# Output projections of a two-layer decoder: the inverted softmax sums are spread over a head's rows by DMA in place of TensorE

## The edit

In the kernel after, the phase has no spreading products, no 0/1 matrix and no PSUM tiles for them. GpSimd loads the sums of each sequence on 128 partitions (four pieces of each head's row), VectorE inverts the four sequences one at a time, GpSimd stores each, and then loads each back in four DMAs that repeat every head's row of 512 inverses over the 16 partitions of its features: 16 DMAs of 128 rows of 2 KB. VectorE multiplies the raw tile with this tile in SBUF. The low part of the weights (proj0) moves from GpSimd to VectorE, and VectorE's program has no loop any more.

```diff
@@ -1593,7 +1593,7 @@
     return prepare
 
 
-def out_proj_phase(nc, name, attnT, w_T, x_in, x_out, exact, rms, xn_out=None, sums=None, inverses=None, spread_dram=None):
+def out_proj_phase(nc, name, attnT, w_T, x_in, x_out, exact, rms, xn_out=None, sums=None, inverses=None):
 
 
 
@@ -1611,12 +1611,11 @@
         w_lo = None if exact else sb("w_lo", [P, KD, D], F32R)
         ones = sb("ones", [P, 2])
         if H:
-            sums_sb = sb("sums_sb", [B * H, S])
-            inv_sb = sb("inv_sb", [B * H, S])
-            inv_head = sb("inv_head", [H, B, S])
-            spread = sb("spread", [H, D])
+            PER = P // H
+            sums_sb = sb("sums_sb", [P, B, S // PER])
+            inv_sb = sb("inv_sb", [P, B, S // PER])
+            inv = sb("inv", [P, B, KD, S])
             raw = [sb(f"raw{p}", [P, KD, P]) for p in range(NS)]
-            factor_ps = [ps(f"factor_ps{p}", [P, KD, P]) for p in range(2)]
         at = [sb(f"at{p}", [P, KD, P]) for p in range(NS)]
         a_hi = [sb(f"a_hi{p}", [P, KD, P], F32R) for p in range(NS)]
         a_lo = [sb(f"a_lo{p}", [P, KD, P], F32R) for p in range(NS)]
@@ -1637,11 +1636,10 @@
         w_in = sem("w_in")
         w_ready = sem("w_ready")
         ones_set = sem("ones_set")
-        sums_in = sem("sums_in")
+        sums_in = [sem(f"sums_in{b}") for b in range(B)]
         inv_ready = sem("inv_ready")
-        inv_stored = sem("inv_stored")
-        inv_in = sem("inv_in")
-        factor_ready = sem("factor_ready")
+        inv_stored = [sem(f"inv_stored{b}") for b in range(B)]
+        inv_in = [sem(f"inv_in{b}") for b in range(B)]
         at_ready = sem("at_ready")
         at_loaded = [sem(f"at_loaded{p}") for p in range(NS)]
         x_loaded = [sem(f"x_loaded{p}") for p in range(NS)]
@@ -1667,15 +1665,7 @@
 
         @block.sync
         def _(sp):
-            if H:
-                sp.dma_start(sums_sb[:, :], sums.rearrange("b h t -> (b h) t")).then_inc(sums_in, 16)
             sp.dma_start(w_raw[:, :, :], w_T).then_inc(w_in, 16)
-            if H:
-                sp.dma_start(spread[:, :], spread_dram).then_inc(inv_in, 16)
-                sp.wait_ge(inv_ready, 1)
-                sp.dma_start(inverses.rearrange("b h t -> (b h) t"), inv_sb[:, :]).then_inc(inv_stored, 16)
-                sp.wait_ge(inv_stored, 16)
-                sp.dma_start(inv_head[:, :, :], inverses.rearrange("b h t -> h b t")).then_inc(inv_in, 16)
 
             def step(st):
                 if st.live(0):
@@ -1744,9 +1734,18 @@
         @block.gpsimd
         def _(pool):
             pool.memset(ones[:, :], 1.0).then_inc(ones_set, 1)
-            if not exact:
-                pool.wait_ge(w_ready, 1)
-                pool.tensor_tensor(w_lo[:, :, :], w_raw[:, :, :], w_hi[:, :, :].bitcast(F32), ALU.subtract).then_inc(w_ready, 1)
+            if H:
+                for b in range(B):
+                    pool.dma_start(sums_sb[:, b, :], sums[b].rearrange("h (a j) -> (h a) j", a=PER)).then_inc(sums_in[b], 16)
+                for b in range(B):
+                    pool.wait_ge(inv_ready, b + 1)
+                    pool.dma_start(inverses[b].rearrange("h (a j) -> (h a) j", a=PER), inv_sb[:, b, :]).then_inc(inv_stored[b], 16)
+                for b in range(B):
+                    pool.wait_ge(inv_stored[b], 16)
+                    for c in range(KD):
+                        heads = inverses[b, c * H // KD:(c + 1) * H // KD, :]
+                        pool.dma_start(inv[:, b, c, :],
+                                       heads.rearrange("h (o t) -> h o t", o=1).to_broadcast([H // KD, D // H, S])).then_inc(inv_in[b], 16)
 
             def step(st):
                 if st.live(0):
@@ -1761,18 +1760,8 @@
         def _(pe):
             pe.wait_ge(w_ready, 1 if exact else 2)
             pe.wait_ge(ones_set, 1)
-            if H:
-                pe.wait_ge(inv_in, 32)
-
-            def step(st):
-                if H and st.live(0):
-                    t, f = st.item(0), st.slot(0, 2)
-                    if st.reused(0, 2):
-                        pe.wait_ge(at_ready, t - 1)
-                    for c in range(KD):
-                        mm = pe.matmul(factor_ps[f][:, c, :], spread[:, c * P:(c + 1) * P],
-                                       inv_head[:, :, :].rearrange("h b t -> h (b t)")[:, bass.ds(t * P, P)], start=True, stop=True)
-                    mm.then_inc(factor_ready, 1)
+
+            def step(st):
                 if st.live(1):
                     t, p = st.item(1), st.slot(1)
                     pe.wait_ge(lo_ready, t + 1)
@@ -1794,19 +1783,24 @@
         @block.vector
         def _(dve):
             if H:
-                dve.wait_ge(sums_in, 16)
-                dve.reciprocal(inv_sb[:, :], sums_sb[:, :]).then_inc(inv_ready, 1)
+                for b in range(B):
+                    dve.wait_ge(sums_in[b], 16)
+                    dve.reciprocal(inv_sb[:, b, :], sums_sb[:, b, :]).then_inc(inv_ready, 1)
+            if not exact:
+                dve.wait_ge(w_ready, 1)
+                dve.tensor_tensor(w_lo[:, :, :], w_raw[:, :, :], w_hi[:, :, :].bitcast(F32), ALU.subtract).then_inc(w_ready, 1)
 
             def step(st):
                 if H and st.live(0):
-                    t, p, f = st.item(0), st.slot(0), st.slot(0, 2)
+                    t, p = st.item(0), st.slot(0)
                     dve.wait_ge(at_loaded[p], 16 * st.uses(0))
                     if st.reused(0):
                         dve.wait_ge(lo_ready, t - NS + 1)
                         if rms:
                             dve.wait_ge(squares_ready, t - NS + 1)
-                    dve.wait_ge(factor_ready, t + 1)
-                    dve.tensor_tensor(at[p][:, :, :], raw[p][:, :, :], factor_ps[f][:, :, :], ALU.mult).then_inc(at_ready, 1)
+                    b, cols = t // NTB, slice(t % NTB * P, t % NTB * P + P)
+                    dve.wait_ge(inv_in[b], 16 * KD)
+                    dve.tensor_tensor(at[p][:, :, :], raw[p][:, :, :], inv[:, b, :, cols], ALU.mult).then_inc(at_ready, 1)
                 if st.live(1):
                     t, p = st.item(1), st.slot(1)
                     dve.wait_ge(y_ready, t + 1)
@@ -1848,7 +1842,7 @@
                     if st.reused(4):
                         dve.wait_ge(xn_stored[p], 32 * (st.uses(4) - 1))
                     dve.tensor_tensor(xn_lo[p][:, :], xn[p][:, :], xn_hi[p][:, :].bitcast(F32), ALU.subtract).then_inc(xn_lo_ready, 1)
-            pipeline(dve, NT, DEPTH, step, NS)
+            unrolled(dve, NT, DEPTH, step, NS)
 
 
 TernarySteps = namedtuple("TernarySteps", "steps start_sync load_next start_scalar sync copy_back scalar bank_free tensor vector")
@@ -3361,7 +3355,7 @@
     qkv_phase(nc, "qkv0", x, w_qkv0, cos0, sin0, ident, 8, qT, kT, v, q_order="hlh", k_order="hhl")
     paired_attention_phase(nc, "attn0", qT, kT, v, attnT, sums, ident, context_split(ctx_rows, *ctx_split))
     out_proj_phase(nc, "proj0", attnT, w_out0, x, x1, False, False, xn_out=xn_split,
-                   sums=sums, inverses=inverses, spread_dram=head_spread0)
+                   sums=sums, inverses=inverses)
     cross_phase(nc, "cross0", xn_split, ctx_split, ctx_slices, x1, x2, scratch("cross_inv", [T // 64, S]), ident, gamma)
     mixture(nc, "ffn0", MIX0, x2, x3, router0, lower8, None, steps0, before, token, fill0, ident, w_up0, w_down0, True,
             last_job=ternary_job(w_rows1, w_qkv1, w_proj1, ident))
@@ -3369,7 +3363,7 @@
 
     qkv_phase(nc, "qkv1", x3, w_qkv1, cos1, sin1, ident, 16, qT, kT, v, gain)
     causal_attention_phase(nc, "attn1", qT, kT, v, attnT, sums, ident, causal)
-    out_proj_phase(nc, "proj1", attnT, w_proj1, x3, x4, True, True, sums=sums, inverses=inverses, spread_dram=head_spread0)
+    out_proj_phase(nc, "proj1", attnT, w_proj1, x3, x4, True, True, sums=sums, inverses=inverses)
     memory_phase(nc, "memory1", x4, x5, ctx_chunks, ctx_rows, ctx_mask, ident)
     mixture(nc, "ffn1", MIX1, x5, out, router1, lower16, bias1, steps1, before, token, fill1, ident, w_up1, w_down1, False)
```

## The program it belongs to

```python
def attention(x, Wq, Wk, Wv, Wo):            # x: 4 x 512 x 512, layer 0 has 32 heads of 16
    ...
    scores = jnp.einsum('bkgqd,bkld->bkgql', qg, k) * SCALE
    attn = jax.nn.softmax(scores, axis=-1)
    out = jnp.einsum('bkgql,bkld->bkgqd', attn, v)
    ...
    return jnp.einsum('bsd,ed->bse', out, Wo)
...
x = x + attention(layernorm(x), ...)         # then x + cross attention, x + experts
...                                          # layer 1: 16 heads of 32, causal,
x = x + ternary_linear(rms_norm(y), w_proj)  # y: the attention's output
```

## The kernel as it stood

| what | value |
|---|---|
| three runs | 2741.57, 2747.46, 2748.35 us; median 2747.46 |
| profiled execution | 2739.86 us, its span 2738.3 us |
| PE, DVE, ACT, POOL busy | 81%, 64%, 45%, 44% of the span |
| proj0: first DMA, first y product, last DMA issue | 578.21, 595.13, 678.14 us |
| proj0: adds of y, first to last of 16 | 600.7 to 669.8 us |
| proj0: add of y of one tile; low part of the tile two further on | at 642.70; at 647.23 for 1.26 us |
| proj1: first DMA, first sums-of-squares product, last add of y | 1971.56, 1988.14, 2054.1 us |
| granted PE clock, 578 to 595, 595 to 605, 605 to 615 | 0.50, 0.69, 1.00 |
| DMA busy in the same stretches, and from 625 to 640 | 0.67, 0.24, 0.51, and 0.79 |

### Profiler output for the unedited kernel

The page is one execution under the profiler, slowest core; times in us unless marked ns, Lnnn a source line. Parts: engine busy times, 40 slices in busy tenths (PEclk is TensorE's granted clock), DMA queues, the critical chain, the costliest instruction groups (busy, mean ns, idle before and its releaser), DMA issues. The chain is left out here.

```text
span 2738.3 us, 41536 instructions
## 1 busy us (share of the span) xinstructions
PE 2212.9 (81%) x12096; PEld 1566.9 (57%) x12096; DVE 1751.6 (64%) x3169; ACT 1226.8 (45%) x1730; POOL 1206.9 (44%) x1152
## 2 busy tenths in 40 slices
PE   6678999956899649699997946699794959599979
PEld 5523333335556327588886935355373736488878
DVE  6458888826566474288885759566336665377755
ACT  2326777732433212288783224255431212388851
POOL 1235433332234346199994102122236134488862
PEclk9859999978899869899998979599897979799999
DMA  5552222137677352334335433444245142466555
GB/s 167 172 195 95 66 65 63 56 96 247 167 175 181 95 199 30 107 131 157 118 100 181 167 138 95 115 110 109 80 166 184 56 174 45 130 204 196 184 172 187
DMA packets 262184, 368.02 MB, mean 134 GB/s; under 512 B 61624, under 2 KB 142808, under 8 KB 258216
## 3 DMA queue, kind: packets, MB, share of 16 engines
q1 hardware_dynamic: 184232, 263.03, 30.8%
q0 software_dynamic: 35584, 82.46, 10.2%
q10 hardware_dynamic: 42240, 20.98, 2.6%
HBM read 365.03 MB, written 118.17 MB: 176 GB/s over the span
## 5 line engine op out<-in xcount | busy, mean ns | idle before, releaser
L1058 DVE TENSOR_REDUCE attn_neg_max<-attn_s_ps 128x1 f32<-128x512 f32 x512 | 323.0, 684 | 85.9 <-PE attn_s_ps L1002 85.7
L965 ACT ACTIVATE attn_probs<-attn_st_ps 128x1024 f32<-128x1024 f32 x256 | 254.4, 1024 | 147.4 <-PE attn_st_ps L983 146.3
L1002 PE MATMUL attn_s_ps<-attn_k_st,attn_q_st 48*128 48x512 f32 x512 | 207.1, 485 | 55.0 <-DMA attn_k_st<-kT_parts 33.7
L1002 PEld LDWEIGHTS attn_s_ps<-attn_k_st,attn_q_st 48*128 48x128 f32 x512 | 91.7, 198 | 223.7 <-DVE attn_neg_max L1058 175.4
L2994 DVE TENSOR_TENSOR ffn0experts_up_lo<-ffn0experts_up_raw,ffn0experts_up_hi 128x1408 fp32r<-128x1408 f32 x80 | 189.7, 2372 | 40.9 <-ACT ffn0experts_up_hi L2890 40.9
L2883 POOL TENSOR_TENSOR ffn0experts_dn_lo<-ffn0experts_dn_raw,ffn0experts_dn_hi 128x1536 fp32r<-128x1536 f32 x40 | 186.8, 4670 | 19.2 <-ACT ffn0experts_dn_hi L2923 17.3
L2994 DVE TENSOR_TENSOR ffn1experts_up_lo<-ffn1experts_up_raw,ffn1experts_up_hi 128x1024 fp32r<-128x1024 f32 x96 | 143.1, 1491 | 48.4 <-ACT ffn1experts_up_hi L2890 48.4
L1545 DVE CUSTOM_DVE_ANT_0 attn_masked<-attn_s_ps,attn_mask 128x512 f32<-128x512 f32 (+3 forms) x256 | 120.9, 490 | 80.4 <-PE attn_s_ps L1483 78.2
L432 POOL TENSOR_TENSOR qkv_q_cos<-qkv_qkv,qkv_cos 128x640 f32<-128x640 f32 x32 | 53.9, 1686 | 246.5 <-ACT qkv_qkv L378 246.5
L983 PE MATMUL attn_st_ps<-attn_q_st,attn_k_st 50*128 50x512 f32 x512 | 160.3, 458 | 2.1 <-DMA attn_q_st<-attn_max_lo 1.1
L2883 POOL TENSOR_TENSOR ffn1experts_dn_lo<-ffn1experts_dn_raw,ffn1experts_dn_hi 128x1024 fp32r<-128x1024 f32 x48 | 136.9, 2851 | 37.5 <-ACT ffn1experts_dn_hi L2923 37.5
(11 more groups left out here) (578 smaller groups left out, 6895.2 us busy)
## 6 DMA issues: line engine op xcount, KB each, us to landing
ffn0experts_up_raw<-in_w_up SPq DMA_DIRECT2D x40, 1408.0 KB
ffn1experts_up_raw<-in_w_up SPq DMA_DIRECT2D x48, 1024.0 KB
ffn0experts_dn_raw<-in_w_down SPq DMA_DIRECT2D x40, 768.0 KB
ffn1experts_dn_raw<-in_w_down SPq DMA_DIRECT2D x48, 512.0 KB
qT_parts<-qkv_qT_hi ACTq DMA_DIRECT2D x48, 256.0 KB
attn_q_st<-qT_parts SPq DMA_DIRECT2D x128, 96.0 KB
attn_q_st<-qT_parts SPq DMA_DIRECT2D x48, 256.0 KB, 3.7
ffn_y<-ffn1experts_y SPq DMA_DIRECT2D x48, 256.0 KB, 3.1
```

The costliest lines, as they stand in the source:

```text
L965: act.activation(probs[g][:, :, :], st_ps[g % 2][:, :, :], ACT.Exp, scale=scale).then_inc(exp_ready, 1)
L1002: pe.matmul(s1_ps[BANK[g]][:, :], q_st[p][half, hp, qt * P:(qt + 1) * P], k_st[p][half, :], start=True, stop=True).then_inc(s1_ready, 1)
L1058: dve.tensor_reduce(neg_max[p % 2][:, col:col + 1], s1_ps[BANK[g]][:, :], AX.X, ALU.max, negate=True).then_inc(s1_read, 1)
```

## On the chip

New time over old: 1.0059, so slower.

The median of the kernel after is 2762.22 us (8 runs, 2753.34 to 2779.22), that of the kernel before 2744.14 us (8 runs). The ratio is 1.0059, 95% interval 1.0037 to 1.0081, so about 16 us slower (0.0059 of 2744; the medians lie 18 us apart). The profiled execution took 2753.61 us, among the fastest of the eight, and so shows only 13.8 us more span than the one before; most of the difference in its spans is in the two projections.

What follows compares the result with a forecast made beforehand. Each projection was taken as a short phase between barriers, where gains and losses go straight into the time. Starts +14, queues +2 and steady part -6 gave about +10 us, 2757 us, with 2745 to 2772 expected.

Steps and rivals of the forecast that it cites:

- The start costs 5 us in each projection: Start of both projections: GpSimd's stores and sixteen broadcast loads, 0.79 us each, delay the first y product by 5 us.
- The sum's +14 us for the starts: Start of both projections: the total forecast loss there, +14 us, including 5 us in each for the later first y.
- The steady part gains 6 us: Later tiles without factor products: some 4 us gained in the second projection, 1 to 3 us in the first; -6 summed.
- The sum's +2 us for the queues: Queues: a forecast loss of +2 us in the sum.
- The strongest way to the other side: Starts cost only 3 us each, second projection runs at PE's 3.1 us a tile: about 2738 us; chance of faster 0.13.

## Afterwards

### Why the prediction was right, and which of its steps missed

The forecast was 2757 us with a range of 2745 to 2772, slower by about 10 us; 2762.22 us came, about 16 us slower than before. The main cause is the late start of both projections: TensorE reaches its first y product 5.1 us later in the first and 5.4 us later in the second projection. With the old start and the steady products left out the kernel took 2754.1 us, a ratio of 0.9994; with the new start and idle products kept in the steady part the ratio was 1.0067; the change itself has 1.0059. So the new start carries the loss, and leaving out the products gives nothing back that can be measured in the whole time.

- "The start costs 5 us in each projection": right in size, and this by luck, since two errors cancelled. The forecast had GpSimd's sixteen broadcast loads begin when the stores were out, about 7.8 us into the phase, and take 0.79 us each. They began 11.2 us into it and took 0.59 us each, and so ended at 20.5 us, where the forecast had them end at 20.3. The cause was put down to these issues, and that was wrong for the most part: with twelve of the sixteen loads moved behind the first low parts the start came only 0.6 and 0.9 us earlier. Two other things are as long: the sums take 5.4 us to land in place of 2.6, beside the weights and first tiles in the DMA engines, and the first sequence's 1 MB of repeated rows releases VectorE 7.4 us after its first issue. The wait for these landings runs beside the issues, and both end within 2 us of each other (VectorE is released at 599.24, GpSimd's first low part starts at 601.15).
- The sum's +14 us for the starts holds 4 us beside the two late starts of 5, and no run shows them for the change. From its first y product to that of the third tile the kernel after took 8.7 us in the first and 9.4 us in the second projection, against 10.9 and 9.9 before, and against 8.1 and 8.7 with the old start and the steady products left out; so the new start cost these two tiles 0.6 to 0.7 us. The granted clock was still 0.50 for 5.0 and 8.4 us after the first y product, against 6.1 and 4.0 before. A cost of this kind shows only in the second projection of the kernel with idle products put back: 13.3 us for the two tiles, the clock at 0.50 for 11.6 us. Counted from TensorE's first product of any kind in the phase, the clock rose after 11.0 and 10.6 us in the kernel before, and after 5.0 and 10.1 us in the kernel after. In all nine traces it was 0.50 from the start of both projections to the first y product.
- "The steady part gains 6 us": the size was right where the clock held. Leaving out the products took 4.2 us off the second projection (59.0 in place of 63.2 us) and 1.4 us off the first (72.8 in place of 74.2, at a slightly lower clock). But this gain is given back in many executions, and that the forecast did not see: it took TensorE's pace after the removal as full. With the products gone TensorE waits for GpSimd's low part, and with the new start its granted clock fell to half again, three times in the second projection, for about 6.8 us each. In the profile of the kernel after, the second projection's y stretch was at 0.78 and took 66.5 us, 4.6 us more than the same code at 0.91 in the kernel changed in that projection only. Of the ten y stretches without the products that the traces hold, six were at 0.78 to 0.86, all with the new start, while the two with the old start were at 0.91 and 0.97; none of the eight with products was under 0.89. Products put back lifted the clock from 0.82 to 0.94 in one kernel, whose ratio did not fall. Why the clock falls more often behind the new start stays open.
- The sum's +2 us for the queues: no run shows them apart. In the kernel after the DMA engines were busy 0.79 to 1.06 from 593 to 609 us, in windows of 2 us, and moved 197 to 285 GB/s; of the 5.00 MB from 591 to 612 us GpSimd's queue moved 4.33. In the first projection's y stretch they were busy 0.80 in place of 0.68, and VectorE waited 4.2 us in all for raw tiles, over both phases, in place of 1.8.
- The strongest way to the other side, with both starts only 3 us late and 3.1 us a tile, did not come: the starts cost nearly twice that, and the second projection with the old start, without the products and with no fall of the clock took 59.0 us for its y, 3.7 us a tile, bound by the chain over VectorE, ScalarE and GpSimd as forecast.

The profiled execution of the kernel after, whose span was 13.8 us longer, divides up so: +5.1 and +5.4 us for the starts, -3.8 and +3.3 us for the y stretches of the first and second projection, +0.1 us for the rest of the two phases, and +3.6 us in phases whose code did not change. The forecast was +14 us for the starts, 10 of them for the late first products, +2 for the queues and -6 for the steady part. The late first products came as forecast. The other terms (the starts' other +4, the +2 and the -6) add up to 0, and the y stretches, in which they would show, changed by -0.5 us together; but there a gain in the first projection stood against a loss to the low clock in the second. That the total fell within the range rests in part on this, and so on luck. The terms are single executions, and the same unchanged code of the first projection was seen at 74.2 and at 77.1 us. Of the 16 us in the median (10 to 22) the starts explain about 10.6; falls of the clock can hold the rest, but how often they come in executions without a trace is not shown.

### What to carry to other kernels

Work taken from an engine that then waits for others shortens the phase only as far as the chain through those others allows; ask first what that chain is, here 3.7 us a tile against 4.04, and weigh this against what the replacement adds at the start of a short phase, where nothing runs beside the transfers. A layout made by repeated rows moves sixteen times the bytes, here 1 MB for the 64 KB of one sequence, at the one moment when nothing can hide it. And look at the order of the first loads: the sums landed after 2.6 us when they were issued ahead of the weights as one DMA, and after 5.4 us when issued beside them as four, on either kind of queue. Whether the order or the division did it was not tested; an order that keeps the small loads first would be the next thing to try.

### What the runs showed of the hardware

- In the first projection of the kernel with twelve of the sixteen loads deferred the loop over four engines stayed in a slow pattern: TensorE waited 3.1 us, then made products at 0.43 us each until the clock rose, 10.28 us for two tiles, the same in each 10 us window from 630 to 670 us. The same code of the steady part also ran without it (in the first projection 70.4 us at 0.94 in the kernel after, against 79.7 us at 0.83 in the kernel changed there only).
- The clock fell only in stretches in which TensorE had waited, but waiting did not always bring a fall. In the three y stretches without a wait of over 0.3 us (all in the second projection, with its products or idle ones in place) it stayed at 1.00 once it had risen; of the fifteen others, fourteen had one to seven falls. The exception has the old start and no steady products: 14 waits for the low part, up to 1.3 us, and no fall. In the y stretch of the same phase of the kernel after there were six such waits, up to 1.4 us, and one of 1.5 us for VectorE, with three falls.
- Sixteen broadcast DMAs of 256 KB took ScalarE 14.1 us to issue on its hardware queue and GpSimd 9.5 us. In the first projection ScalarE needed about 0.6 us for each of the second to ninth, and 1.1 to 1.2 us for each of the last six. The sums landed after 5.4 us from either.
